# A hybrid-layer kernel on eight cores: token-product steps set between the v chunks of the next pair's first tile

**Trace summary.** How to read it: one execution, slowest core, us unless ns; L and a number is a source line. 1 busy time by engine, 2 the same in 40 slices (tenths; PEclk the granted TensorE clock), 3 DMA queues, 4 the chain that set the end, 5 groups by cost and what they waited for, 6 DMA issues and landing times.

```text
span 5549.6 us, 88357 instructions; the slowest of 8 cores (5494.6 to 5549.6 us)
## 1 busy us (share of the span) xinstructions
PE 4911.4 (88%) x35504; PEld 2549.5 (46%) x35504; DVE 1883.7 (34%) x2968; ACT 1303.6 (23%) x2016; POOL 579.7 (10%) x458
## 2 busy tenths in 40 slices
PE   3289999997788988888699999979979996999999
PEld 1144444443456656655444444434435543444444
DVE  2166667775232332332221121112334421211121
ACT  0033333333011010110022222213323422222221
POOL 2122222332000000000000100002200001000100
PEclk7699999998889999988799999989989998999999
DMA  9945554443411121111321111144433114121111
GB/s 168 131 129 138 145 134 116 115 113 102 160 66 64 46 70 66 47 63 66 122 107 46 50 57 59 48 98 108 114 116 97 47 50 170 59 71 46 47 59 40
DMA packets 231967, 492.35 MB, mean 89 GB/s; under 512 B 17040, under 2 KB 107152, under 8 KB 217744
## 3 DMA queue, kind: packets, MB, share of 16 engines
q1 hardware_dynamic: 156720, 302.05, 18.1%
q0 software_dynamic: 19552, 100.73, 8.6%
q10 hardware_dynamic: 55296, 83.91, 5.1%
HBM read 402.81 MB, written 150.99 MB: 100 GB/s over the span
## 4 chain that ended last, share of the span: by engine, by line
PE 80%; DMA 7%; issue 5%; DVE 3%; ACT 2%; another core or an unknown queue 2%; ACTq 1%; POOL 1%; DVEq 0%; SPq 0%; POOLq 0%
PE psY L815 8%; PE psA L1042 8%; PE psP L1057 8%; PE psA L1057 8%; PE psP L1042 8%; PE psA L531 6%; PE psP L531 5%; PE psA L772 4%; PE psP L772 4%; PE psY L1460 4%; DMA aX<-w1t 2%; PE psP L1429 2%; PE psA L1429 2%; PE psT L544 2%
## 5 line engine op out<-in xcount | busy, mean ns | idle before, releaser
L531 PE MATMUL psA<-aW,aX 128*128 128x512 bf16 x2048 | 485.2, 386 | 66.4 <-DVE aX L445 59.5
L531 PE MATMUL psP<-aW,aX 128*128 128x512 bf16 x2048 | 480.5, 383 | 19.2 <-DVE aX L449 19.2
L1042 PE MATMUL psA<-aX,aW 128*128 128x512 bf16 x2048 | 467.0, 381 | 24.4 <-DVE aX L950 24.4
L1042 PE MATMUL psP<-aX,aW 128*128 128x512 bf16 x2048 | 462.9, 379 | 0.0
L815 PE MATMUL psY<-aX,aW 128*128 128x256 bf16 x4096 | 451.3, 273 | 1.2 <-DVE aX L716 1.2
L1057 PE MATMUL psA<-aX,aW 128*128 128x512 bf16 x2048 | 447.2, 379 | 0.0
L1057 PE MATMUL psP<-aX,aW 128*128 128x512 bf16 x2048 | 447.2, 379 | 0.0
L815 PEld LDWEIGHTS psY<-aX,aW 128*128 128x128 bf16 x4096 | 400.1, 98 | 49.4 <-issue 1.2
L340 ACT COPY aX<-psT 64x1024 bf16<-64x1024 bf16 x256 | 257.7, 1007 | 613.8 <-PE psT L544 515.9
L959 DVE SCALAR_TENSOR_TENSOR ring<-psA,al_sb,ring 128x512 f32<-128x512 f32 x64 | 48.0, 750 | 977.0 <-PE psA L1057 977.0
L278 POOL TENSOR_TENSOR aX<-ring,aX 128x512 bf16<-128x512 f32 x256 | 277.9, 1086 | 907.4 <-DVE aX L480 893.2
(11 more groups left out here) (157 smaller groups left out, 5334.5 us busy)
## 6 DMA issues: line engine op xcount, KB each, us to landing
sqs<-aX SPq DMA_DIRECT2D x32, 1024.0 KB, 7.0
aX<-sqs SPq DMA_DIRECT2D x16, 2048.0 KB, 7.6
aX<-x SPq DMA_DIRECT2D x16, 1024.0 KB, 8.4
aX<-w1t ACTq DMA_DIRECT2D x64, 256.0 KB, 3.3
aX<-w2t ACTq DMA_DIRECT2D x64, 256.0 KB, 3.0
aX<-w1n ACTq DMA_DIRECT2D x64, 256.0 KB, 2.6
aX<-w2n ACTq DMA_DIRECT2D x64, 256.0 KB, 2.6
ring<-x SPq DMA_DIRECT2D x16, 1024.0 KB, 5.5
```

What stands on the lines that cost most here:

```text
L531: i = pe.matmul(k.pb4[c % 4][:, 0:512], xn3[:, e, (t % 2) * 128:(t % 2 + 1) * 128], w4[:, c, e, :], start=(e == 0), stop=(e == 7))
L1042: i = pe.matmul(k.pb4[hfc % 4][:, 0:512], w1s[:, hfc, c, :], k.FXN3[:, c, :], start=(c == 0), stop=(c == 7))
```

**Old kernel.**

- time, median of 3: 5541.97 us
- profiled execution: time, span: 5551.48 us, 5549.6 us
- spans of the 8 cores: 5494.6 to 5549.6 us
- mean granted TensorE clock of the cores: 0.938 to 0.943
- TensorE matmul busy, of the span: 4911.4 us (88%)
- VectorE, ScalarE, GpSimd busy: 34%, 23%, 10%
- queue q8 (instructions): 291 packets, 4.77 MB
- pass pb, TensorE (from 1506 us to 2715 us): busy, granted clock: 1053.7 of 1209 us, 0.90

**Reference program.**

```python
q = (x @ Wq).reshape(b, s, h, dh)
k = (x @ Wk).reshape(b, s, h, dh)
v = (x @ Wv).reshape(b, s, h, dh)
q = jax.nn.relu(q) * SCALE
k = jax.nn.relu(k)
kv = jnp.einsum('bsid,bsjd->bsdj', k, v)
out = jnp.einsum('bsid,bsdj->bsij', q, kv)
q_norm = jnp.einsum('bsid,bsd->bsi', q, k.sum(axis=2))
out = out / (q_norm[..., None] + EPS)
out = out.reshape(b, s, h * h)
return out @ Wo + bo
...
x = x + _L0_attn_a_ref(_layernorm(x, axis=-1), ...)
x = x + _L0_ffn_ref(_layernorm(x, axis=-1), ...)
x = x + _L0_attn_b_ref(_layernorm(x, axis=-1), ...)
x = x + _L0_ffn_ref(_layernorm(x, axis=-1), ...)
```

**Modification.** The eight steps of the token products of pair m and the eight v chunks of the first tile of pair m+1 now alternate on TensorE and on VectorE: step 0, chunk 0, step 1, chunk 1, and so on. So that both can be in flight, the first tile's v chunks go to the two transposes' banks, read as f32, in place of `pb4`. The second tile's chunks with the transposes and then the output product follow as before. ScalarE's copies keep their order. The first pair's first tile has nothing to alternate with, and neither have the last pair's token products. Number and size of the matmuls and copies are the same.

```diff
--- before.py
+++ after.py
@@ -604,6 +604,7 @@
     k.PQT = vw(k.aX, 36864, 128, 8192, BF16)
     k.S2P = vw(k.aX, 53248, 128, 8192, BF16).rearrange("q (i t) -> q i t", i=32)
     k.XR = k.ring
+    k.psV = [k.psT[0][:, :].bitcast(F32), k.psT[1][:, :].bitcast(F32)]
     k.wv4 = k.wA.rearrange("q (n c f) -> q n c f", n=8, c=8)
     k.wo3 = k.wB.rearrange("q (i o) -> q i o", i=32)
 
@@ -683,24 +684,28 @@
 
 def pb_act(k, act):
     pb_act_v(k, act, 0)
-    pb_act_s2(k, act, 0)
     for m in range(16):
+        pb_act_s2(k, act, m)
         if m + 1 < 16:
             pb_act_v(k, act, m + 1)
-            pb_act_s2(k, act, m + 1)
-
-
-def pb_dve_v(k, dve, m):
-    for t in range(2):
-        for c in range(8):
-            dve.wait_ge(k.v_mm2, m * 16 + t * 8 + c + 1)
-            if m > 0:
-
-                dve.wait_ge(k.v_tr, (m - 1) * 8 + c + 1)
-            dve.tensor_copy(out=k.pvb[t][:, c * 512:(c + 1) * 512],
-                            in_=k.pb4[c % 4][:, 0:512]).then_inc(k.v_evac, 1)
-            if t == 1 and c >= 3 and c % 2 == 1:
-                pb_dve_vt(k, dve, m, c - 2)
+
+
+def pb_dve_v(k, dve, m, t, c):
+
+    bank = k.psV[c % 2] if t == 0 else k.pb4[c % 4]
+    dve.wait_ge(k.v_mm2, m * 16 + t * 8 + c + 1)
+    if m > 0:
+
+        dve.wait_ge(k.v_tr, (m - 1) * 8 + c + 1)
+    dve.tensor_copy(out=k.pvb[t][:, c * 512:(c + 1) * 512],
+                    in_=bank[:, 0:512]).then_inc(k.v_evac, 1)
+
+
+def pb_dve_v_second(k, dve, m):
+    for c in range(8):
+        pb_dve_v(k, dve, m, 1, c)
+        if c >= 3 and c % 2 == 1:
+            pb_dve_vt(k, dve, m, c - 2)
     pb_dve_vt(k, dve, m, 7)
 
 
@@ -710,11 +715,10 @@
                     in_=k.psT[w % 2].rearrange("d (j p) -> d p j", j=8)).then_inc(k.v_trd, 1)
 
 
-def pb_dve_s2(k, dve, m):
-    for s in range(8):
-        dve.wait_ge(k.s2_mm, m * 8 + s + 1)
-        dve.tensor_copy(out=s2_rows(k, 0, s),
-                        in_=s2_bank(k, 0, s).rearrange("q (p i) -> q i p", i=32)).then_inc(k.s2_lo, 1)
+def pb_dve_s2(k, dve, m, s):
+    dve.wait_ge(k.s2_mm, m * 8 + s + 1)
+    dve.tensor_copy(out=s2_rows(k, 0, s),
+                    in_=s2_bank(k, 0, s).rearrange("q (p i) -> q i p", i=32)).then_inc(k.s2_lo, 1)
 
 
 def pb_dve_add(k, dve, m):
@@ -729,14 +733,17 @@
 
 
 def pb_dve(k, dve):
-    pb_dve_v(k, dve, 0)
-    pb_dve_s2(k, dve, 0)
+    for c in range(8):
+        pb_dve_v(k, dve, 0, 0, c)
+    pb_dve_v_second(k, dve, 0)
     for m in range(16):
+        for s in range(8):
+            pb_dve_s2(k, dve, m, s)
+            if m + 1 < 16:
+                pb_dve_v(k, dve, m + 1, 0, s)
         if m + 1 < 16:
-            pb_dve_v(k, dve, m + 1)
+            pb_dve_v_second(k, dve, m + 1)
         pb_dve_add(k, dve, m)
-        if m + 1 < 16:
-            pb_dve_s2(k, dve, m + 1)
 
 
 def pb_pe_vtr(k, pe, m, w):
@@ -755,51 +762,66 @@
     i.then_inc(k.v_tr, 1)
 
 
-def pb_pe_v(k, pe, m):
+def pb_pe_v(k, pe, m, t, c):
     xn3 = ch8(k.PXN)
-    pe.wait_ge(k.b_xn_ld, 16 * (m + 1))
-    for t in range(2):
-        for c in range(8):
-            n = m * 16 + t * 8 + c
-            if m == 0 and t == 0 and c % 2 == 0:
-                pe.wait_ge(k.wv_ld[c // 2], 32)
-            if t == 0 and c < 4 and m > 0:
-
-                pe.wait_ge(k.s2_lo if c % 2 == 0 else k.s2_hi, m * 8 - 1 + c // 2)
-            elif n >= 4:
-                pe.wait_ge(k.v_evac, n - 3)
-            for e in range(8):
-                i = pe.matmul(k.pb4[c % 4][:, 0:512], xn3[:, e, t * 128:(t + 1) * 128],
-                              k.wv4[:, c, e, :], start=(e == 0), stop=(e == 7))
-            i.then_inc(k.v_mm2, 1)
-            if t == 1 and c >= 2:
-                pb_pe_vtr(k, pe, m, c - 2)
+    n = m * 16 + t * 8 + c
+    bank = k.psV[c % 2] if t == 0 else k.pb4[c % 4]
+    if t == 0 and c == 0:
+        pe.wait_ge(k.b_xn_ld, 16 * (m + 1))
+        if m > 0:
+            pe.wait_ge(k.v_tra, m * 4)
+            pe.wait_ge(k.v_trd, m * 4)
+    if m == 0 and t == 0 and c % 2 == 0:
+        pe.wait_ge(k.wv_ld[c // 2], 32)
+    if t == 0 and c >= 2:
+        pe.wait_ge(k.v_evac, n - 1)
+    if t == 1 and c >= 4:
+        pe.wait_ge(k.v_evac, n - 3)
+    if t == 1 and c < 4 and m > 0:
+
+        pe.wait_ge(k.s2_lo if c % 2 == 0 else k.s2_hi, m * 8 - 1 + c // 2)
+    for e in range(8):
+        i = pe.matmul(bank[:, 0:512], xn3[:, e, t * 128:(t + 1) * 128],
+                      k.wv4[:, c, e, :], start=(e == 0), stop=(e == 7))
+    i.then_inc(k.v_mm2, 1)
+
+
+def pb_pe_v_second(k, pe, m):
+
+    for c in range(8):
+        pb_pe_v(k, pe, m, 1, c)
+        if c == 2:
+            pe.wait_ge(k.v_evac, m * 16 + 8)
+        if c >= 2:
+            pb_pe_vtr(k, pe, m, c - 2)
     pb_pe_vtr(k, pe, m, 6)
     pb_pe_vtr(k, pe, m, 7)
 
 
-def pb_pe_s2(k, pe, m):
+def pb_pe_s2_begin(k, pe, m):
     pe.wait_ge(k.b_q_ld, 16 * (m + 1))
     pe.wait_ge(k.v_evac, (m + 1) * 16)
     pe.wait_ge(k.v_tra, (m + 1) * 4)
     pe.wait_ge(k.v_trd, (m + 1) * 4)
-    for s in range(8):
-        n = m * 8 + s
-        if s >= 2:
-            pe.wait_ge(k.s2_lo, n - 1)
-            pe.wait_ge(k.s2_hi, n - 1)
-        for u in range(16):
-            tok = s * 16 + u
-            for half in range(2):
-                p0 = half * 64
-                v = k.PVT[p0:p0 + 64, tok * 64:(tok + 1) * 64]
-                pe.matmul(s2_bank(k, half, s)[0:64, u * 32:(u + 1) * 32], v,
-                          k.PQT[p0:p0 + 64, tok * 64:tok * 64 + 32], start=True, stop=True,
-                          tile_position=(p0, 0))
-                i = pe.matmul(s2_bank(k, half, s)[64:128, u * 32:(u + 1) * 32], v,
-                              k.PQT[p0:p0 + 64, tok * 64 + 32:tok * 64 + 64], start=True, stop=True,
-                              tile_position=(p0, 64))
-        i.then_inc(k.s2_mm, 1)
+
+
+def pb_pe_s2(k, pe, m, s):
+    n = m * 8 + s
+    if s >= 2:
+        pe.wait_ge(k.s2_lo, n - 1)
+        pe.wait_ge(k.s2_hi, n - 1)
+    for u in range(16):
+        tok = s * 16 + u
+        for half in range(2):
+            p0 = half * 64
+            v = k.PVT[p0:p0 + 64, tok * 64:(tok + 1) * 64]
+            pe.matmul(s2_bank(k, half, s)[0:64, u * 32:(u + 1) * 32], v,
+                      k.PQT[p0:p0 + 64, tok * 64:tok * 64 + 32], start=True, stop=True,
+                      tile_position=(p0, 0))
+            i = pe.matmul(s2_bank(k, half, s)[64:128, u * 32:(u + 1) * 32], v,
+                          k.PQT[p0:p0 + 64, tok * 64 + 32:tok * 64 + 64], start=True, stop=True,
+                          tile_position=(p0, 64))
+    i.then_inc(k.s2_mm, 1)
 
 
 def pb_pe_wo(k, pe, m):
@@ -819,14 +841,18 @@
 
 
 def pb_pe(k, pe):
-    pb_pe_v(k, pe, 0)
-    pb_pe_s2(k, pe, 0)
+    for c in range(8):
+        pb_pe_v(k, pe, 0, 0, c)
+    pb_pe_v_second(k, pe, 0)
     for m in range(16):
+        pb_pe_s2_begin(k, pe, m)
+        for s in range(8):
+            pb_pe_s2(k, pe, m, s)
+            if m + 1 < 16:
+                pb_pe_v(k, pe, m + 1, 0, s)
         if m + 1 < 16:
-            pb_pe_v(k, pe, m + 1)
+            pb_pe_v_second(k, pe, m + 1)
         pb_pe_wo(k, pe, m)
-        if m + 1 < 16:
-            pb_pe_s2(k, pe, m + 1)
 
 
 
```

**After the run.** The kernel after takes 5381.73 us (median of all four executions; 5377.93 us for the quickest), against 5541.97 us before (median of all three). The two times above give 0.971, inside that interval. The execution in the profile of the kernel after took 5385.44 us, with a span of 5383.6 us on its slowest core, 166.0 us less than before.

What follows compares the result with a forecast made beforehand. TensorE was taken to set the time, its token products starved of instructions. Per pair 19.1 us becomes 6.5, a gain of 12.6, less 1.6; 15 x 11 = 165 us, 5542 - 165 = 5377 us, range 5335 to 5435.

Steps and rivals of the forecast that it cites:

- Instructions arrive too slowly for a burst of tiny matmuls: Token products: 64 tiny matmuls with 64 weight loads per step outrun instruction arrival; "issue" waits 61.3 and 49.7 us.
- No work is removed, and the last pair stays as it was: Pairs of token tiles: the same work is only interleaved; the last pair's steps stay, so 15 pairs gain.
- The clock: Token products and first v chunk: granted clock 0.68, chunk 3.6 us instead of 1.73; dense chunks should keep it up.
- the cost of a token-product step between two chunks: Interleaved token products: 0.6 us per step, so 8 x 0.6 + 1.73 = 6.5 us per pair.
- starved steps and changes of tile shape: Interleaved steps: 1.6 us per pair taken off the 12.6 us gain for these.
- A second term: Token products through first v chunk, before the change: 0.6 + 14.9 + 3.6 = 19.1 us per pair.
- The strongest way to the other side: Alternating steps and chunks: fetch stays the limit, 28 us of chunks at half rate, about 5572 us; no separate chance.

**Why the prediction was right in its mechanism, and which term was off.**

**The main cause of the outcome.** The kernel is faster because TensorE no longer runs out of instructions among the token products, and so no longer drops to half clock. Between the first and the last matmul of the output product, TensorE's idle time fell by 125.4 us (155.3 to 29.9 us) and its busy time by 40.6 us (1066.2 to 1025.6 us), with the same 15361 matmuls; that is the 166.0 us. In the lines of the token products, the waits that nothing in the profile explains ("issue") fell from 126.5 to 11.6 us, and the waits for copies from 16.0 to 2.2 us. The busy time fell with the granted clock at 0.99 in place of 0.90. In the pair that was looked at, the first v chunk behind the token products ended 3.6 us after their last step before the change, in place of 1.73, and the next one 2.12 us later, 2.3 us in all.

**Instructions arrive too slowly for a burst of tiny matmuls: right.** A step of the token products is 64 matmuls and 64 weight loads in 0.56 us. With the banks alone changed and the order kept, the kernel took as long as before (ratio 1.0025, interval 0.9975 to 1.0074), so the alternation is the cause. With a third pair of banks for the token products, three steps ran back to back and the fourth came 5.1 us later; the ratio was 0.9982 (0.9960 to 1.0003), so the copies are not. With each small matmul issued twice in the alternating order the "issue" waits came back, 114.4 us in the token products and the chunks against 13.0 us, and the kernel took 5619.63 us. The Trainium skill, in "Runtime: NRT & Kernel Launch", section "Instruction fetch mechanics", says that an engine's sequencer fetches its instructions over a DMA queue of its own in blocks of 256 instructions (16 KiB). The trace agrees: 4.77 MB in 291 packets are 16.4 KB each, and 16384 more instructions made 64 more packets. The same section calls the cost of crossing a block mostly hidden; here it was not, with 126.5 us over the 16 pairs.

**No work is removed, and the last pair stays as it was: right.** After the change the eight steps of the last pair, with no chunk beside them, still took 13.6 us from first to last. In the other pairs, where no hole fell among the steps, a slot of one step and one v chunk took an even 2.45 us.

**The clock: right.** Before, the granted clock was 0.50 (1.2 GHz) in the stretch with the holes, where TensorE was busy 4.08 of 10.40 us, and in the first v chunk behind it. After, it is 1.00 (2.4 GHz) through the alternation of the pair that was looked at, where TensorE was busy 19.43 of 19.60 us. The Trainium skill, in "TensorE: Matmul & The Clock Gate", section "Part 1: The HAM clock gate", has it that the throttled state is the default and activity lifts it; this trace agrees, with 0.50 where TensorE was mostly idle and 1.00 where it was busy.

**The step that failed: the cost of a token-product step between two chunks.** The sum took it at 0.6 us, as in a burst without holes, and so 6.5 us for eight steps and a chunk. It measured 2.45 - 1.73 = 0.72 us, so 7.5 us even in a pair without a hole. Starved steps did remain: over the 15 alternating pairs the seven slots from the first step to the last took 18.1 us on average, where the even pace gives 7 x 2.45 = 17.2 us, and one pair took 22.7 us. From the start of the first step to the end of the last chunk, less seven chunks, that is 0.6 + 18.1 + 1.9 - 7 x 1.73 = 8.5 us on average. The prediction had 8.1 us there: 6.5, and 1.6 us for starved steps and changes of tile shape together. Why a step costs 0.72 us between chunks and 0.56 us in a burst stays open.

**A second term was off the other way.** The time before was taken at 19.1 us per pair, from one pair: 0.6 us, 14.9 us for the other steps, 3.6 us for the first chunk. The 15 bursts that were to gain took 15.2 us on average, and the slow chunk behind the first one, 0.4 us more, was put at nothing; that makes 19.8 us. So the time before was taken 0.7 us too low and the time after 0.4 us too low. The forecast was 11 us for each of 15 pairs and 5377 us; measured were 81.6 - 70.2 = 11.4 us and 5381.73 us. That the time came so close is in part luck: the two errors had to offset each other.

**The strongest way to the other side did not come about, but its limit is near.** It was that the fetch stays the limit at every step and drags the chunks to half clock, for 5572 us. A slot holds 144 instructions in 2.45 us, 59 per us. In one burst with the transfers of x held back the queue brought 256 in 3.9 us, 66 per us; late in the burst of before that was looked at, two steps, 256 instructions, took 5.2 to 5.7 us, 45 to 49 per us. With 272 instructions in a slot, a slot took 4.6 us on average, 59 per us again, and the kernel was slower than before (5619.63 us). So 59 per us is about what arrives with the transfers beside it, and the alternation asks for just that.

**What the prediction did not separate.** It read the holes as fetch and did not ask what part came from the bulk transfers beside it. With the store and load of x moved out of the token products, "issue" fell from 126.5 to 82.5 us and the kernel took 5507.31 us in one execution, at least 31 us less than before on that chip. So transfers lengthen the starved waits, but most of the waiting is there without them.

**What to carry to other kernels.**

When "issue" stands ahead of short matmuls and no copy is late, count instructions per microsecond, not columns: spread the burst among long matmuls until the mean rate fits what the instruction queue brings. In this kernel 59 per us ran almost without waits, and slots that wanted 82 per us (272 in 3.31 us) were starved. The banks that made this order possible gained nothing by themselves (ratio 1.0025). Waits for copies inside the starved burst were hardly worth removing either (ratio 0.9982): most of them turned into starved waits.

**What the runs showed of the hardware that was not expected.**

In the burst that was looked at with no bulk transfer on the DMA engines, blocks of 256 instructions still came 3.9 us apart, although each holds only some 16 KB. Why they are that far apart is not settled: a delay of the queue, and the moment at which the next block is asked for, would look the same here.

Small matmuls, each on a quarter of the array, overlapped. A v chunk puts 8 x 512 columns through in 1.73 us, so 64 matmuls of 32 columns one behind the other would take 0.86 us by that rate, an estimate; with their weight loads they took 0.56 us while instructions lasted. Between v chunks the same step took 0.72 us.
